# A recurrent layer whose step opens its sums behind the loop's back edge

**Profiler page.** How to read it: one execution, slowest core, us unless ns; L and a number is a source line. 1 busy time by engine, 2 the same in 40 slices (tenths; PEclk the granted TensorE clock), 3 DMA queues, 4 the chain that set the end, 5 groups by cost and what they waited for, 6 DMA issues and landing times.

```text
span 2258.0 us, 162741 instructions
## 1 busy us (share of the span) xinstructions
PE 2064.0 (91%) x62504; PEld 1955.2 (87%) x62504; DVE 2058.4 (91%) x17923; ACT 1298.7 (58%) x8721; POOL 333.7 (15%) x785
## 2 busy tenths in 40 slices
PE   8999999999999999999999999999999999999987
PEld 8888888888888888888888888888888888888886
DVE  8999899999999999999999999999999999999988
ACT  5555555555555555555555555555555555555554
POOL 3111111111111111111111111111111111111110
PEclk9999999999999999999999999999999999999995
DMA  1000000000000000000000000000000000000000
GB/s 55 23 23 14 23 17 20 23 14 23 23 14 23 14 23 23 13 23 23 14 23 14 23 23 14 23 21 16 23 14 23 23 14 23 18 18 23 14 18 13
DMA packets 20724, 45.68 MB, mean 20 GB/s; under 512 B 2608, under 2 KB 2608, under 8 KB 20016
## 3 DMA queue, kind: packets, MB, share of 16 engines
q1 hardware_dynamic: 19584, 35.66, 4.7%
q10 hardware_dynamic: 432, 0.02, 0.0%
HBM read 18.89 MB, written 16.78 MB: 16 GB/s over the span
## 4 chain that ended last, share of the span: by engine, by line
DVE 46%; PE 39%; ACT 8%; issue 7%; DMA 0%; POOLq 0%; DVEq 0%
PE set_bank L339 38%; DVE aux_bank L534 20%; DVE aux_bank L524 15%; ACT aux_bank L409 8%; DVE aux_s L534 4%; DVE hist L471 4%; DVE hist L477 4%; PE in_bank L293 1%; PE set_bank L302 0%; DMA wz_whole<-wz_dram 0%; DVE wz_rest L454 0%; DVE wh_rest L454 0%; DVE zpart L500 0%; DVE wz_part L459 0%; DVE xpart L466 0%
## 5 line engine op out<-in xcount | busy, mean ns | idle before, releaser
L339 PE MATMUL set_bank<-hist,wh_part 128*128 128x24 bf16 x49152 | 1405.4, 173 | 173.4 <-DVE hist L477 163.7
L339 PEld LDWEIGHTS set_bank<-hist,wh_part 128*128 128x128 bf16 x49152 | 1306.6, 96 | 270.2 <-DVE hist L477 262.4
L409 ACT ACTIVATE aux_bank<-aux_bank 128x8 f32<-128x8 f32 x3072 | 497.8, 162 | 894.4 <-DVE aux_bank L524 894.3
L524 DVE TENSOR_REDUCE aux_bank<-set_bank 128x8 f32<-128x24 f32 x3072 | 588.7, 192 | 180.6 <-PE set_bank L339 147.9
L293 PE MATMUL in_bank<-xpart,wz_part 128*128 128x128 bf16 x9072 | 677.0, 218 | 0.0
L477 DVE TENSOR_TENSOR hist<-hist 128x8 f32<-128x8 f32 x4092 | 616.0, 162 | 0.0
L534 DVE TENSOR_TENSOR_SCAN aux_bank<-aux_bank,zu 128x16 f32<-128x16 f32 x3072 | 594.8, 194 | 1.7
L471 DVE TENSOR_TENSOR hist<-hist 128x8 f32<-128x8 f32 x4092 | 575.6, 161 | 0.0
L415 ACT ACTIVATE hist<-aux_bank 128x8 f32<-128x8 f32 x3072 | 539.3, 176 | 51.8
L293 PEld LDWEIGHTS in_bank<-xpart,wz_part 128*128 128x128 bf16 x9072 | 522.6, 96 | 0.0
L248 POOL TENSOR_TENSOR zpart<-zpart 128x128 f32<-128x128 f32 x504 | 201.8, 400 | 883.7 <-DVE zu L481 878.7
(11 more groups left out here) (31 smaller groups left out, 67.1 us busy)
## 6 DMA issues: line engine op xcount, KB each, us to landing
xpart<-x_dram SPq DMA_DIRECT2D x64, 256.0 KB, 2.7
y_dram<-ybuf SPq DMA_DIRECT2D x64, 256.0 KB, 2.2
wz_whole<-wz_dram SPq DMA_DIRECT2D x4, 256.0 KB, 4.7
wh_whole<-wh_dram SPq DMA_DIRECT2D x4, 256.0 KB, 5.9
alpha_s<-alpha_dram ACTq DMA_DIRECT2D x1, 2.0 KB, 4.0
hist<-h_dram ACTq DMA_DIRECT2D x1, 16.0 KB, 4.4
bias_s<-bias_dram ACTq DMA_DIRECT2D x1, 2.0 KB, 4.7
```

What stands on the lines that cost most here:

```text
L339: mm = pe.matmul(part_sets(j), w_block("h", w, j, k), upper(hist[:, before, :, cols(k)]), start=False, stop=(i == FINAL[j]), skip_group_ch ...
L409: nc.scalar.activation(gate_pairs(j)[:, 1::2], aux[j][:, SUM_AT:SUM_AT + B], ACT.Sigmoid)\
L524: dve.tensor_reduce(aux[j][:, SUM_AT:SUM_AT + B], part_sets(j).rearrange("p a c -> p c a"), AX.X, ALU.add).then_inc(pre_sum[j], 1)
```

**Starting point.**

| What | Value |
|---|---|
| Time, median of 3 runs | 2258.95 us (2256.0 to 2260.86) |
| Span of the profiled execution | 2258.0 us |
| PE, busy | 2064.0 us (91%) |
| PE weight loads, busy | 1955.2 us (87%) |
| DVE, busy | 2058.4 us (91%) |
| ACT, busy | 1298.7 us (58%) |
| Chain that ended last, by engine | DVE 46%, PE 39%, ACT 8%, issue 7% |
| L339, state passes | 49152, 173 ns each; 173.4 us idle before them, 163.7 of it until DVE L477 |
| L302, identity passes | 4096, 173 ns each |
| L293, input passes in the loop's bank | 9072, 218 ns each |

**Computes.**

```python
def step(h, z_t):
    gate = sigmoid(h @ Wh.T + z_t @ Wz.T + b)     # Wh, Wz: 512 x 512
    h_new = tanh(h * (1.0 - alpha) + gate * z_t)
    return h_new, h_new
y = x + scan(step, h0, x)
```

**Patch.** The passes that open step n stood at the end of step n - 1, with the first ones ahead of the loop; they now stand at the beginning of step n. Their wait for `pre_sum` is then also met at the very first step, for which VectorE clears the four sums once and counts that. All counts of `pre_sum` are higher by one, so the sigmoid waits for one more.

```diff
-            pe.wait_ge(in_split, BLK)
-            open_step(0)
-
             pe.wait_ge(w_part01, 2 * CH)
             pe.wait_ge(w_part2["h"], CH)
...
                     now = t + s_body
+                    if s == 0:
+
+                        pe.wait_ge(in_split, now + BLK)
+                    for j in chunks:
+
+                        pe.wait_ge(pre_sum[j], now + 1)
+                    open_step(s_body)
                     arrived = 0
...
                         multiply_input(in_bank, (parity + ahead) % 2, j, k)
-                    if not (last and s_body == BODY - 1):
-                        if s == BLK - 1:
-
-                            pe.wait_ge(in_split, now + 1 + BLK)
-                        for j in chunks:
-
-                            pe.wait_ge(pre_sum[j], now + 1)
-                        open_step((s_body + 1) % BODY)
...
-                act.wait_ge(pre_sum[j], now + 1)
+                act.wait_ge(pre_sum[j], now + 2)
...
                 dve.memset(gate_pairs(j), 0.0).then_inc(aux_clear, 1)
+                dve.memset(aux[j][:, SUM_AT:SUM_AT + B], 0.0).then_inc(pre_sum[j], 1)
```

**Estimate beforehand.** The prediction took each step to be bound by a closed chain across the engines, with change only at the back edges. Gains and losses nearly cancelled, 30 times 0.03 us or 1 us less: 2258 us, range 2249 to 2266.

**After the run.** Change in run time: +1.7%.

The changed kernel takes 2296.28 us (median, 2295.47 to 2299.11) against 2256.91 us (2256.0 to 2260.86): a ratio of 1.0171, 95% interval 1.0159 to 1.0184. It is slower by 39 us, 1.3 us for each of the 30 back edges. The profiled execution spans 2295.3 us.

What follows compares the result with a forecast made beforehand.

Steps and rivals of the forecast that it cites:

- The edge costs 0.43 us before, at 30 edges: At the back edge, 0.47 us of issue before the first state pass against 0.04 us; about 13 us in all, 0.6%.
- Inside a body nothing changes: Within a loop body TensorE's order stays the same; only at the back edge do branch and identity passes change places.
- The branch costs the same 0.67 us wherever it stands: At TensorE's back edge, 0.67 us behind the input passes too, so state passes start where they did: no gain.
- The sequencer gets ahead of the input passes and takes the branch earlier: At TensorE's back edge, possible gain because the branch no longer waits for the last sum; hiding most of it: 2249 us or below.
- 0.1 to 0.3 us either way per edge, about equal: Per back edge, earlier branch against five waits and identity passes now on the path; 30 times 0.03 us, 1 us less.
- The strongest way to slower: At 30 back edges the branch gets no lead; five waits and the fetch gap cost 0.25 us more each: 2266 us.

**Why the prediction was wrong.**

The forecast was 2258 us, no change to speak of; the kernel took 2296.28 us against 2256.91 us. The main cause is not the new order of the passes by itself. The change leaves other numbers of instructions ahead of two loops, and at both back edges the engine then waits for a fetch of its instructions. On VectorE, the four clears put ahead of its loop are enough: added to the kernel before, with TensorE's program untouched, they alone made it 2296.52 us against 2258.37. VectorE then entered its loop 1.88 us (median) after its branch in place of 0.53 us, and the first sum of the body came that late. On TensorE, the new order together with a loop that starts eight instructions earlier is also enough: with the clears moved to GpSimd the kernel took 2302.14 us, TensorE's branch 2.12 us (median). Each alone costs 38 to 44 us, both together 39 us, since the two engines stall in the same gap. So mending one of them brought nothing: with TensorE's loop started 80 instructions later its branch was back at 0.44 us, but the clears were still on VectorE, and the kernel took 2293.44 us.

That it is a wait for a fetch shows in the times of the packets on the instruction queues, over the nine traces. All 168 taken branches of TensorE longer than 0.7 us ended 1.38 to 1.49 us after the end of the last 16 KB packet before that, whether the packet had started 1.65 us ahead of the branch or 0.1 us behind its start. At all 150 slow edges of VectorE an 8 KB packet started 0.08 to 0.38 us behind the branch, and the loop was entered 1.75 to 1.98 us after that start; at the 120 quick ones no such packet started sooner than 1.14 us behind the branch, after the loop had been entered. That these packets hold the block of the target is read from their times.

Step by step:

- *The edge costs 0.43 us before, at 30 edges.* Right as a reading of the kernel before. It did not tell how much worse an edge can get: with the change an edge and the steps behind it lose 1.3 us more.
- *Inside a body nothing changes.* Right for the order: the median step is 2.145 us before and after, from one first state pass to the next. The loss lies at the edge step (median 2.55 us before, 3.68 us after) and in the steps behind it.
- *The branch costs the same 0.67 us wherever it stands.* This is the step that failed. TensorE's branch went from a median of 0.36 us to 1.88. Its cost hangs on when the last fetch ahead of it starts: 2.5 us ahead of the branch before the change, 0.5 us after it (medians). From the last input load to the identity loads 2.09 us passed where 0.67 us were reckoned.
- *The sequencer gets ahead of the input passes and takes the branch earlier.* It does: at one edge of the changed kernel the branch starts at 372.4, when the nine input loads (372.44 to 372.95) have not begun. It gained nothing: the branch then lasted 2.14 us.
- *0.1 to 0.3 us either way per edge, about equal.* With both loops at their old places the new order took 2265.98 us against 2258.37, 7.6 us or 0.25 us per edge, slower. The size was right and the balance was not. In the profiled execution the branch ended 0.15 us earlier than before, counted from the first weight load of the body's last state passes (2.15 us in place of 2.30), but from its end to the next step's state loads 0.70 us passed in place of 0.25: hint, waits and identity passes cost more than the lead brought back. The strongest way to slower that was named, 2266 us, is what the order costs alone, though it went by a branch without any lead.
- *VectorE.* The forecast did not mention the four clears put ahead of VectorE's loop, and so put them at nothing without a reason; that failed too. They run once; what they cost is VectorE's edge, 0.53 us before and 1.88 us after, at each of the 30 edges.
- *The clock.* Not reckoned with. In the changed kernel TensorE's granted clock is at 0.50 after the gap, for 6.8 us at one edge, and the first two steps behind an edge take 2.37 and 2.35 us (medians) in place of 2.15 and 2.22. Of the 37 us between the two traces 25.5 us lie in the 30 edge steps and about 12 us net in the other steps, among them those at the lower clock.

Left open is why one place of TensorE's loop does harm with the new order and little with the old one. The old order at the new place took 2268.29 us, the new order at the old place 2265.98, both together (without VectorE's stall) 2302.14. The packets show as much: counted from the first weight load of the body's last state passes (medians), the new order takes the branch at 1.12 us in place of 1.95. The last fetch starts 0.4 to 0.6 us ahead of that load in the kernel before and with either the new order or the new place, but 0.65 us behind it with both. So with both the branch comes 0.83 us earlier and the fetch 1.2 us later than before, and the lead shrinks from 2.5 to 0.5 us. Why the fetch starts so late is not known, and the place alone does not decide it: with the four clears added to the kernel before, TensorE's program untouched, its fetch started 0.66 us behind that load as well (median). Nor was VectorE's loop tried with other counts than four: the packet that starts only behind the branch shows what is waited for, not the rule by which a place is good or bad.

**What to carry to other kernels.**

A back edge is priced by looking at every engine that has one: from its branch to the first instruction of its loop, and at the packets of the instruction queues around it. Instructions added or taken out ahead of a loop, however cheap, can change when the instructions behind its back edge are fetched: here 0.5 us of an edge became 1.9 us. When a fix of one stalled engine brings nothing, look for another engine that stalls in the same gap before giving up the theory of stalls.

**What the runs showed of the hardware that was not expected.**

- Four instructions ahead of VectorE's loop changed its edge from 0.53 us to about 1.9 us, at every one of the 30 edges.
- TensorE's sequencer took its branch while state passes and all nine input passes were still to run.
- Four clears ahead of VectorE's loop cost 38 us, the new order with TensorE's late branch 44 us without them, and both together 39 us.
- TensorE's granted clock was 1.00 up to a gap of 1.93 us and 0.50 after it (2.4 and 1.2 GHz).
